# Wide-and-cross network: the row product on ScalarE and TensorE, six row slots, parked upper parts

## What was changed

The row product moves. ScalarE multiplies the gathered rows in their slot by p, in place, when the tile has been turned and stored (`times_p`). TensorE turns the product, 19 blocks a tile, into the banks `yb`, two blocks of a chunk at a time, between the matmuls of the next three tiles (`turn_y`). VectorE only adds the two bias terms and takes the statistics (`y_block`). The slots grow from four to six, since a slot is free only when its product has been turned. `xT` holds two tiles in place of four. The hidden layer's upper half is copied into the two PSUM banks `tp` (`park_h`), and VectorE takes the lower half from there. Six tiles are held for the read-out in place of four (four of them go out to memory and come back turned), so ten are read back; and the read-out weights are asked for earlier in the second layer.

```diff
-    SLOTS = 4
+    SLOTS = 6
-    HELD = 4
+    HELD = 6
     READS = TILES - HELD
+    BACK = HELD - 2
...
+        Y_EVEN, Y_ODD, Y_OWN = {34: 2, 56: 3, 72: 4, 98: 5, 122: 6}, {34: 7, 56: 8, 72: 9}, {132: 0, 143: 1}
...
 # GpSimd, before the gathers of tile t
                 if t >= SLOTS:
-                    pool.wait_ge(s_hi, GROUPS * (t - SLOTS + 1))
-                    pool.wait_ge(s_spill[s], 16 * (t // SLOTS))
+                    pool.wait_ge(s_yfill, turned(t - SLOTS))
...
 # ScalarE
+            def park_h(t):
+                act.wait_ge(s_lo, GROUPS * (t + 2))
+                act.wait_ge(s_hhi, t + 1)
+                for q in range(2):
+                    nc.scalar.copy(tp[q][:, :].rearrange("p (m r) -> p m r", m=TB),
+                                   hp[t % 2][:, 0, TB * q:TB * (q + 1), :]).then_inc(s_park, 1)
+
+            def times_p(t):
+                s = t % SLOTS
+                act.wait_ge(s_rownum, t // 2 + 1)
+                act.wait_ge(s_tp, GROUPS * (t + 1))
+                if t < READS:
+                    act.wait_ge(s_spill[s], 16 * (t // SLOTS + 1))
+                nc.scalar.activation(nat[:, s, 0:D], nat[:, s, 0:D], ACT.Copy,
+                                     scale=pqt[:, 0, t % 2:t % 2 + 1]).then_inc(s_times, 1)
...
                 upper_h(t - 1)
-                relu_h1(t, [1, 2])
+                relu_h1(t, [1])
+                if t < TILES - 1:
+                    park_h(t - 1)
+                relu_h1(t, [2])
+                if t % 2:
+                    times_p(t - 1)
+                relu_h1(t, [3])
+                if t % 2:
+                    times_p(t)
+                relu_h1(t, [4])
                 if t % 2:
                     spread_rows(t // 2)
-                relu_h1(t, [3, 4])
...
 # VectorE
             def lower_h(t):
-                dve.wait_ge(s_hhi, t + 1)
-                v.scalar_tensor_tensor(out=hp[t % 2][:, 1, :, :], in0=hf[t % 2], scalar=sc_h[:, t:t + 1],
-                                       in1=hp[t % 2][:, 0, :, :], op0=ALU.mult, op1=ALU.subtract).then_inc(s_hlo, 1)
+                if t < TILES - 2:
+                    for q in range(2):
+                        m = slice(TB * q, TB * (q + 1))
+                        dve.wait_ge(s_park, 2 * t + q + 1)
+                        v.scalar_tensor_tensor(out=hp[t % 2][:, 1, m, :], in0=hf[t % 2][:, m, :], scalar=sc_h[:, t:t + 1],
+                                               in1=tp[q][:, :].rearrange("p (m r) -> p m r", m=TB),
+                                               op0=ALU.mult, op1=ALU.subtract).then_inc(s_hlo, 1)
...
-            def y_pair(c, h):
...
-                    step(q, v.tensor_tensor(y[:, 0:n * C].rearrange("p (k r) -> p k r", k=n),
-                                            xT[:, p, 0, YK * g:YK * g + n, :], xT[:, p, 1, YK * g:YK * g + n, :],
-                                            ALU.add))
...
-                    step(q, v.scalar_tensor_tensor(out=yk, in0=spread[:, 0, :].unsqueeze(1).broadcast_to([PT, n, C]),
-                                                   scalar=1.0, in1=yk, op0=ALU.mult, op1=ALU.mult))
...
+            def y_block(c, g):
+                n, y = min(YK, KT - YK * g), yb[g % 2]
+                before = 2 * KT * c + 2 * YK * g
+                if g == 0:
+                    dve.wait_ge(s_spread, c + 1)
+                dve.wait_ge(s_yfill, YBLOCKS * c + g + 1)
+                for row, b in enumerate((b0, b1x)):
+                    for k in range(n):
+                        yk = y[:, k * C:(k + 1) * C]
+                        if row:
+                            dve.wait_ge(s_ystep, before + k + 1)
+                        v.scalar_tensor_tensor(out=yk, in0=spread[:, c % 2, row, :], scalar=b[:, YK * g + k:YK * g + k + 1],
+                                               in1=yk, op0=ALU.mult, op1=ALU.add).then_inc(s_ystep, 1)
+                for k in range(n):
+                    dve.wait_ge(s_ystep, before + n + k + 1)
+                    last = v.bn_stats(y_stats[:, YK * g + k, c * BN:(c + 1) * BN], y[:, k * C:(k + 1) * C])
+                last.then_inc(s_yfree, 1)
...
 # VectorE, last stage
             for q in range(M3 * N2):
-                if q < READS - 6:
+                if q < READS - 8:
                     read_out(1)
...
 # TensorE
             def turn(t, g):
...
+                if t >= 2 and g == 0:
+                    pe.wait_ge(s_hlo, 2 * (t - 1))
...
+            def turn_y(c, g):
+                if g == 0:
+                    pe.wait_ge(s_times, 2 * (c + 1))
+                    pe.wait_ge(s_spread, c + 1)
+                if c or g >= 2:
+                    pe.wait_ge(s_yfree, YBLOCKS * c + g - 1)
+                for k in range(min(YK, KT - YK * g)):
+                    for j in range(2):
+                        o, f = k * C + j * PT, (YK * g + k) * PT
+                        last = nc.tensor.transpose(yb[g % 2][:, o:o + PT], nat[:, (2 * c + j) % SLOTS, f:f + PT], ident)
+                last.then_inc(s_yfill, 1)
...
+                if t >= 2 and n in (Y_ODD if t % 2 else Y_EVEN):
+                    turn_y(t // 2 - 1, (Y_ODD if t % 2 else Y_EVEN)[n])
+                if t % 2 and t < TILES - 1 and n in Y_OWN:
+                    turn_y(t // 2, Y_OWN[n])
...
 # TensorE, second layer: the last chunk's y between the matmuls, then the held tiles
+                        if j == 1 and m < 3 and k % 4 == 0 and 5 + 2 * m + k // 4 < YBLOCKS:
+                            turn_y(CHUNKS - 1, 5 + 2 * m + k // 4)
-                        if j == 2 and m == 1 and k < GROUPS:
+                        if j == 1 and m == 3 and k < GROUPS:
...
-            for i in range(HELD):
-                last = turned_times(side[:, XA + 2 * i:XA + 2 * i + 2], READS + i, lambda k, n: ay_p[:, k, 0:n], 1, range(KT))
+            for i in [*range(BACK, HELD), *range(BACK)]:
+                if i < BACK:
+                    pe.wait_ge(s_xtin[i], 16)
+                last = turned_times(side[:, XA + 2 * i:XA + 2 * i + 2], held[i], lambda k, n: ay_p[:, k, 0:n], 1, range(KT))
```

More of the change, by code:

```diff
@@ L78, in wide_cross_mlp @@
               for q in range(2)]
-        xT_sb = sb("xT_sb", [PT, 2 * KT * C])
-        xT = xT_sb[:, :].bitcast(f16).rearrange("p (b s k c) -> p b s k c", b=2, s=2, k=KT)
+        xT_sb = sb("xT_sb", [PT, 2 * DP])
+        xT = [xT_sb[:, j * DP:(j + 1) * DP].bitcast(f16).rearrange("p (s k r) -> p s k r", s=2, k=KT) for j in range(2)]
         nat = sb("nat", [PT, SLOTS, DP])
@@ L115, in wide_cross_mlp @@
         read_slots = [w2_raw[:, :, :].rearrange("p k m -> p (k m)")[:, 0:D], nat[:, 1, 0:D], words(0, D)]
+        held = [*(nat[:, 2 + i, :].bitcast(f16).rearrange("p (s k r) -> p s k r", s=2, k=KT) for i in range(BACK)), *xT]
         vec_sb = sb("vec_sb", [PT, vec.shape[1]])
@@ L230, in wide_cross_mlp @@
         s_rownum, s_bcast, s_spread = sem("s_rownum"), sem("s_bcast"), sem("s_spread")
-        s_ystep, s_yused = sem("s_ystep"), sem("s_yused")
+        s_times, s_yfill, s_yfree = sem("s_times"), sem("s_yfill"), sem("s_yfree")
+        s_ystep, s_park = sem("s_ystep"), sem("s_park")
+        s_xtout, s_xtin = [sem(f"s_xtout{j}") for j in range(2)], [sem(f"s_xtin{i}") for i in range(BACK)]
         s_acc = sem("s_acc")
@@ L276, in place, with turned @@
             return (t // 2) % 2, t % 2
+        def turned(t):
+            return YBLOCKS * (t // 2 + 1)
         start_banks = [*tp, *yb, side]
@@ L334, in _ @@
                     spill(t)
[L335 to L339, removed]
+                u = t + 2
+                if SLOTS <= u < TILES:
+                    sp.wait_ge(s_yfill, turned(u - SLOTS))
+                    numerical(u)
+                if READS <= t < READS + BACK:
+                    turned_out(t)
                 if t:
                     h_out(t - 1)
-                if t == TILES - 2:
-                    sp.wait_ge(s_hi, GROUPS * t)
-                    h_in(0)
+            sp.wait_ge(s_yfill, turned(TILES - 3))
+            h_in(0)
             sp.wait_ge(s_acc, M1 * TILES)
@@ L355, in _ @@
             x_in(1)
+            sp.wait_ge(s_yfill, turned(TILES - 1))
+            for i in range(2):
+                sp.wait_ge(s_xtout[i % 2], 16 * (BACK // 2))
+                turned_in(i)
             sp.wait_ge(s_acc2, M2 * 2)
@@ L360, in _ @@
                 x_in(i)
+            sp.wait_ge(s_acc2, M2 * N2)
+            for i in range(2, BACK):
+                turned_in(i)
             sp.wait_ge(s_zo, 1)
-            sp.dma_start(out.rearrange("(t p) o -> t (p o)", p=PT), zT[:, :]).then_inc(s_out, 16)
+            sp.dma_start(out.rearrange("(t p) o -> t (p o)", p=PT), zT).then_inc(s_out, 16)
             sp.wait_ge(s_out, 16)
@@ L491, in upper_w2 @@
                 act.wait_ge(s_fold1, 1 if k < EARLY else 2)
+                if k == 0:
+                    act.wait_ge(s_yfill, turned(TILES - 5))
```

(116 more changed lines are left out.)

87 lines of the change are left out of this document (30 added, 57 removed).

## The computation

```python
x = concatenate([emb_tables[f, categorical[:, f]] for f in 26] + [numerical], axis=1)   # 2048 x 2353
h = bn(relu(x @ w1.T + b1), g1, be1)          # 1024 wide
h = bn(relu(h @ w2.T + b2), g2, be2)          # 512 wide
h = h @ w3.T + b3                             # 256 wide
xc = x
for i in range(3):                            # the cross network
    s = xc @ cross_alphas[i]
    xc = xc * s[:, None] + cross_bias[i] + xc
z = bn(concatenate([xc, h], axis=1), bn_g, bn_b)
return sigmoid(z @ wf.T + bf)
```

## Baseline

| what | value |
|---|---|
| median of three runs | 745.43 us |
| profiled execution, its own time | 743.19 us |
| its span | 741.4 us |
| TensorE busy | 628.9 us (85%) |
| VectorE busy | 568.9 us (77%) |
| ScalarE busy | 258.4 us (35%) |
| GpSimd busy | 437.5 us (59%) |
| last gather ends | 545.6 us |
| share of GpSimd in the chain of waits | 56%, issue 18% |
| VectorE, y in PSUM: sum of halves, product, bias terms, statistics | 50.2 + 49.3 + 122.7 + 54.1 us |
| ScalarE, sum of squares of a row slot (2353 columns), one | 2.17 us |
| VectorE, one read-out of a stored tile with its statistics, at the end | 3.1 us |
| idle TensorE ahead of the turning, ended by a gather | 29.1 us |

### Profiler output for the unedited kernel

One profiled execution on the slowest core, in us unless ns is written; L12 is line 12 of the kernel. 1 busy time (PEld: TensorE's weight loads), 2 busy tenths in 40 slices (PEclk: granted clock), 3 DMA queues, 4 the chain that ended last, 5 costly groups with the idle time before them and its releaser, 6 DMA issues.

```text
span 741.4 us, 20997 instructions
## 1 busy us (share of the span) xinstructions
PE 628.9 (85%) x9088; PEld 561.7 (76%) x9088; DVE 568.9 (77%) x1528; ACT 258.4 (35%) x458; POOL 437.5 (59%) x437
## 2 busy tenths in 40 slices
PE   0059699999989989897989898899969899989967
PEld 0059599999989879897989898899969854454437
DVE  5878367987888696687779785967876869997791
ACT  0085533233333414331432424143313235344320
POOL 5777777777777777777777777777730003232100
PEclk9999799999999999998999999989989999999975
DMA  8953544535354545545353533433350067125240
GB/s 311 405 116 39 103 89 82 128 42 130 40 128 66 104 66 104 117 51 128 42 130 39 130 65 38 65 38 66 40 162 2 30 261 268 66 89 237 70 192 1
DMA packets 25053, 79.33 MB, mean 107 GB/s; under 512 B 9840, under 2 KB 10240, under 8 KB 21120
## 3 DMA queue, kind: packets, MB, share of 16 engines
q0 software_dynamic: 13312, 19.20, 23.9%
q1 hardware_dynamic: 11648, 58.80, 20.4%
HBM read 55.11 MB, written 22.85 MB: 105 GB/s over the span
## 4 chain that ended last, share of the span: by engine, by line
POOL 56%; issue 18%; DVE 12%; PE 10%; ACT 2%; DMA 1%; SPq 0%; DVEq 0%; POOLq 0%; ACTq 0%
POOL nat L378 56%; DVE yb L741 2%; PE tiny L1322 2%; PE acc L1084 2%; PE acc L1085 1%; PE acc L1086 1%; DVE arena L937 1%; DMA nat<-table,index 1%; DVE yb L728 1%; DVE y_stats L747 1%; DVE yb L734 1%; PE tp L1086 1%; PE tp L1084 1%; PE tp L1085 1%; DVE w_raw L937 1%
## 5 line engine op out<-in xcount | busy, mean ns | idle before, releaser
L378 POOL DMA_INDIRECT nat<-table,index x416 | 413.4, 994 | 132.0 <-issue 126.5
L1084 PE MATMUL acc<-xT_sb,arena 128*128 128x128 f16 x2304 | 410.7, 222 | 10.0 <-ACT arena L422 6.4
L1085 PE MATMUL acc<-xT_sb,arena 128*128 128x128 f16 x2304 | 410.3, 222 | 0.0
L1086 PE MATMUL acc<-xT_sb,arena 128*128 128x128 f16 x2304 | 410.0, 222 | 0.0
L1084 PEld LDWEIGHTS acc<-xT_sb,arena 128*128 128x128 f16 x2304 | 231.4, 100 | 12.1 <-ACT arena L422 7.7
L1085 PEld LDWEIGHTS acc<-xT_sb,arena 128*128 128x128 f16 x2304 | 229.6, 100 | 1.7
L1086 PEld LDWEIGHTS acc<-xT_sb,arena 128*128 128x128 f16 x2304 | 229.5, 100 | 0.0
L741 DVE SCALAR_TENSOR_TENSOR yb<-spread,vec_sb,yb 128x256 f32<-128x256 f32 x304 | 122.7, 483 | 0.0
L422 ACT ACTIVATE arena<-acc,vec_sb,iv_h 128x128 f32<-128x128 f32 x128 | 56.5, 453 | 131.8 <-PE acc L1156 131.8
L386 POOL TENSOR_TENSOR arena<-arena 128x512 f16<-128x512 f32 x16 | 23.5, 1470 | 128.9 <-ACT arena L530 128.9
L1112 PE MATMUL tp<-const_sb,nat 128*128 128x128 f32 x293 | 54.1, 315 | 45.2 <-DMA nat<-table,index 29.1
(11 more groups left out here) (272 smaller groups left out, 849.7 us busy)
## 6 DMA issues: line engine op xcount, KB each, us to landing
x_spill<-nat SPq DMA_DIRECT2D x12, 1176.5 KB, 5.6
arena<-w1t SPq DMA_DIRECT2D x4, 2048.0 KB, 18.2
h_spill<-arena SPq DMA_DIRECT2D x16, 512.0 KB, 3.1
nat<-table,index POOLq DMA_INDIRECT x416
arena<-h_spill SPq DMA_DIRECT2D x3, 2048.0 KB, 8.0
w_raw<-x_spill SPq DMA_DIRECT2D x4, 1176.5 KB, 5.2
nat<-x_spill SPq DMA_DIRECT2D x4, 1176.5 KB, 5.3
arena<-x_spill SPq DMA_DIRECT2D x4, 1176.5 KB, 5.4
```

The lines of the kernel that those rows point to most:

```text
L378: nc.gpsimd.indirect_dma_start(nat[:, s, f * E:(f + 1) * E], None, table_rows, bass.IndirectOffsetOnAxis(ap=index[:, t, f:f + 1], axis=0), ...
L1084: mm(out, w(0), x(0), start=first, stop=False)
L1085: mm(out, w(0), x(1), start=False, stop=False)
L1086: return mm(out, w(1), x(0), start=False, stop=last)
```

## Timing with the edit

Change in run time: -3.5%.

The changed kernel took 717.83 us (median of four runs, 717.68 to 719.26), the kernel before 744.89 us beside it. The ratio is 0.9651, with a 95% interval of 0.9631 to 0.9671: 27 us gained where 15 were forecast, inside the forecast range at its lower edge.

What follows compares the result with a forecast made beforehand. The prediction took GpSimd's gathers to bound the first-layer tiles, with TensorE a close match. It counted 12 us there plus 3 us behind the gathers, 15 us in all, for 730 us, 717 to 746 us in 8 of 10 cases.

Steps and rivals of the forecast that it cites:

- the excess to go: First-layer tiles: gathers beyond 0.94 us each exceed by about 22 us in total, of which some 18 us should go.
- Six slots buy nothing by themselves: First-layer gathers: more slots alone gain nothing, as no gather waits for a slot.
- 6 of the 18 us: First-layer tiles: only 12 us of the 18 were counted, with TensorE's close match, its early lag and possible stalls.
- one group of four: TensorE in the tiles: four transposes hold the stream for 0.44 us, so 19 more cost 2.1 us per tile.
- TensorE's backlog from the start: First-layer tiles: TensorE's early lag no longer melts away, at 32.4 us per tile against 32.5 for 26 gathers.
- 12 of them for the tiles: First-layer tiles: of some 18 us of gather excess expected to go, 12 us count as gain.
- 3 us on balance: Behind the gathers: added TensorE work against fewer VectorE read-outs, earlier readout weights and perhaps faster final products, 3 us gained.
- about 8 us of added TensorE work: Behind the gathers: TensorE takes on about 8 us of y transposes and held products.
- two read-outs lost and four more moved out of the last stage: Behind the gathers: VectorE loses two read-outs of 3.1 us, and four more leave the last stage.
- The earlier read-out weights: Last stage: the readout weights should be ready about 4 us earlier against the third layer's end.
- The 64 final products: Last stage: the last 64 products, run before at a granted clock of 0.50, may run faster.
- The slower end: Odd tiles: late y banks cost TensorE 3 us or more each, giving about 752 us; slower by over 0.5%: 0.14.

## Looking back

### Why the prediction was right in its cause and too small in its size

**The main cause.** The old kernel was paced by 416 gathers on GpSimd, and VectorE lengthened them. Two of its operations, the hidden layer's lower half and the sum of the two halves of x, read two large operands from SBUF. The change removes both forms from beside the gathers, these fell from 413.4 to 393.5 us, and the last tile was turned 17.4 us earlier. With only these two forms changed in the kernel before (its y left out the lower half of x), and VectorE as busy as ever (569.0 us), the time fell from 744.8 to 725.7 us: 19 of the 27 us. The prediction named this cause and put the excess to go at 18 us; 19.9 us went, 19 of them where the two forms met gathers.

The Trainium skill says, on the page "SBUF — State Buffer", section "Who interferes with whom", that a VectorE instruction with two SBUF inputs contends with a GpSimd instruction that reads SBUF, and that one with at most one, outside the two-port modes, does not. The traces here agree for a gather that reads its row numbers from SBUF: 2.00 us beside the two-operand form, 0.94 us beside the one-operand form of about the same length.

**Six slots buy nothing by themselves.** The forecast held: no gather waited for one of four slots before, with six the wait came to 0.3 us in the whole run, and with four slots and the two forms changed the last tile was turned only 0.8 us later than after the full change. The slots are needed because a product stays in its slot until it has been turned.

**TensorE was to give back 6 of the 18 us. It gave back about 5.** The forecast put a tile on TensorE at 32.4 us with the turned product, against 32.5 us for its 26 gathers, and added something for stalls. Measured, most tiles took 31.4 or 31.7 us from one turning to the next: with 14 transposes fewer a tile, four tiles in which TensorE hardly waited for gathers fell from 126.2 to 121.8 us, 0.08 us each, where 0.11 had been read from one group of four. But two early tiles took 38.7 and 36.9 us, where the old kernel took 37.1 and 31.1, with one wait of 3.6 us for a y bank among them, and by the end TensorE had made up only part of that. The last tile's rows had landed at 529.8 us and TensorE turned them at 535.5, 5.7 us later; before, it turned them 0.4 us after they landed. So the size was about right by luck: tiles after these two cost less than forecast, and TensorE's backlog from the start, which was not to melt away, did melt at about 1 us a tile, but not to nothing.

**The step that failed: the forecast took 18 us for the gathers, kept 12 of them for the tiles, and stopped at the gathers' own length.** What hung on the last gather was put too small or left out: 2.7, 2.0 and 4.4 us, 9.1 us in all. To the last turning 17.4 us came instead of 12.

- The last gather ended 20.7 us earlier, not 18: 19.9 us of shorter gathers and 0.9 us less waiting for the row numbers at the start. Some 0.8 us of the 19.9 lie in the first 60 us, where the gathers are held mainly by the split of the first layer's weights, which the change leaves as it is.
- The last tile's rows landed 3.9 us after the last gather, not 5.9. The second layer's first load, 2 MB, no longer runs beside them. In the four kernels whose load starts 1.6 to 2.9 us ahead of the last gather's end, 0.4 us behind a store of 0.5 MB, the old one and the three made from it, landing took 5.9 to 7.0 us; in the changed kernel, with the load behind the gathers and a 0.5 MB store beside the last one, 3.9 us; in the three made from it, with neither beside it, 2.3 to 2.4 us. The load's place was not tried alone.
- Before, TensorE stood for 7.0 us ahead of the last tile, and its granted clock over the 15 us around was 0.77; after, it is 1.00. From the last turning to the second layer it was 0.91 before and is 1.00 after. The old kernel also held TensorE for 3.1 us before the last accumulation, where ScalarE had served the second layer's weights ahead of an activation that freed a bank; the change puts that activation first, and the wait is gone. For that stretch TensorE needed 43.3 us before and 38.9 after. The kernel with only the two operand forms changed still waits for the last gather and for ScalarE, has a granted clock of 0.90 there, and still needs 44.0 us. How the 4.4 us divide between clock and order was not tried alone.

**Behind the gathers: 3 us on balance were forecast; 8.0 us came, the 4.4 us above and 3.6 us behind them.** The forecast set about 8 us of added TensorE work against gains that, by its balance of 3, come to some 11 us. The layers took 3.0 us more, with most of the last chunk's transposes in them. The last stage took 6.6 us less, products of two more held tiles included, because two read-outs stand in it where six stood and TensorE no longer waits 8.4 us for the sum that VectorE forms last; with four read-outs put back that wait was 6.3 us and the kernel took 722.1 us. Cost and gain were both smaller than forecast, so 3.6 us against 3 is luck in part. The forecast had two read-outs lost and four more moved out of the last stage, which is two too many: of twelve, two fall away, and the last stage has four fewer in all. The earlier read-out weights had nothing to give there, as TensorE's only long wait in the old last stage was the one for that sum. The 64 final products did not run faster: 13.8 us at a granted clock of 0.50, the lower of TensorE's two levels (1.2 GHz), before and after, although TensorE came to them with no gap.

**The slower end** was to come from late y banks, 3 us or more in each odd tile. It did not: TensorE found a bank taken only twice, 5.1 us in the whole run (total, times, longest).

```profile
PE yb L1209 <- DVE y_stats L789: 5.1, 2, 3.6
```

In sum, up to the last turning: 20.7 us from the gathers' end and 2.0 from their landing, less 5.3 that TensorE fell behind, is 17.4. With 4.4 from there to the second layer, and 6.6 less 3.0 behind it, that makes the 25.4 us between the profiled spans (741.4 and 716.0 us); the forecast had 15.

### What to carry to other kernels

Where GpSimd's gathers pace a kernel, look at the longest of them and at which VectorE operation lies beside each: moving one operand of two such operations to PSUM, one of them also cut in two, brought 19 of the 27 us here, with VectorE as busy as before. A busy engine has more room than its share suggests when its gaps are waits for the very thing that gets faster; price added work by a kernel that leaves most of it out rather than by one group in a trace. Work of the engine that ends last, such as VectorE's read-outs here (6.6 us), is best moved to where that engine still waits for others.

### What the runs showed of the hardware

A held gather waits for the operation that runs when it begins, and from there takes most of its full time. In the kernel before, VectorE's lower half of the hidden tile, with two operands in SBUF, and the gather that started just after it:

```profile
370.07 1.27 DVE L678 SCALAR_TENSOR_TENSOR arena<-arena,sc_h 128x1024 f16<-128x1024 f32 x1
...
370.15 2.00 POOL L378 DMA_INDIRECT nat<-table,index  x1 [0.30 <-issue]
```

The operation ends at 371.34 us and the gather at 372.15, 0.81 us later. When such operations follow each other, the traces show both outcomes. The gather of 2.75 us before, which started at 338.38 us, ended 0.81 us after the last of three in a row. In the changed kernel with the upper half read from SBUF again, in two halves of about 0.75 us each, a gather that met both ended about 0.8 us after the first alone:

```profile
394.04 1.42 DVE L738 SCALAR_TENSOR_TENSOR arena<-arena,sc_h 128x512 f16<-128x512 f32 x2 [1.68 <-ACT tp L471]
...
394.13 1.47 POOL L406 DMA_INDIRECT nat<-table,index  x1 [0.30 <-issue]
```

What decides between the two was not tried.

In the kernel before with only the sum of halves relieved, the uncut lower half held 12 gathers for 10.2 us together; cut into two halves, with both operands still in SBUF, it held 13 for 3.6 us in the changed kernel. The places in the tile differ between the two, so this is a comparison and not a test of the cut alone.

How long the last gather's rows took to land went with what the hardware queue moved beside them: 5.9 to 7.0 us with a 2 MB load and a 0.5 MB store issued 0.4 us ahead of it (four kernels), 3.9 us with such a store alone (one), 2.3 to 2.4 us with neither (three).
